# Graph attention over sparse rows: small VectorE operations moved to GpSimd, and the last two light tiles decoded together

## The diff under test

- The small operations after the layer-norm statistics (variance plus epsilon, negated mean) go from VectorE into the GpSimd stage `root`; the clamp of `rank` for tiles 2 to 7 and the row gain and diagonal of `keep` become the GpSimd stages `clamp` and `scale`; one reduction of each decode becomes the GpSimd copy `over`, and the other is done once, in `room`.
- The scores are computed negated, so that the row minimum goes through the leaky function as one more column, and the two operations `m_slope` and `neg_max` are gone.
- Tiles 7 and 8 form one decode group.
- The cell number of the light tiles no longer comes from a matmul of its own (`cell_w`, `cell_no`): it lies in the 128th row of the mask ring and of `pack_w`, put there by small DMAs that ScalarE issues at the start. The heavy tile has two weights of its own.
- Most of the flag's computation becomes the stage `room`, which stands between `bounds 5` and `rank 7`, and `flags 0` stands before the last two `elu`. The sums of `h` go out of the score rows in nine small DMAs instead of one.
- The tables of all engines are ordered anew.

```diff
-GROUPS = [(0,), (1,), (2,), (3, 4), (5, 6), (7,), (8,)]
+GROUPS = [(0,), (1,), (2,), (3, 4), (5, 6), (7, 8)]
+POOL_CLAMPS = [2, 3, 4, 5, 6, 7]
 VECTOR_ORDER  (its end)
-  keys 16, stats 10, bounds 5, rank 7, keys 17, decode 6, pick 11, elu 1, z 8, max 4, bounds 6, rank
-  8, keep 4, pick 12, z 9, elu 2, max 5, stats 11, keep 5, z 10, elu 3, max 6, stats 12, keep 6, elu
-  4, z 11, max 7, keep 7, elu 5, z 12, max 8, keep 8, elu 6, elu 7, elu 8, flags 0
+  keep 3, stats 10, keys 16, keys 17, decode 5, z 8, elu 1, max 4, bounds 5, room 0, rank 7, rank 8,
+  inv 4, keep 4, pick 11, z 9, max 5, elu 2, inv 5, keep 5, z 10, max 6, pick 12, inv 6, keep 6, elu
+  3, stats 11, elu 4, stats 12, elu 5, z 11, max 7, inv 7, keep 7, z 12, max 8, elu 6, inv 8, keep 8,
+  flags 0, elu 7, elu 8
 sync
-                sp.wait_ge(zs_ready, NCHUNK)
-                sp.wait_ge(max_ready, NTILE)
-                sp.dma_start(h_sums[:, :], zs[SPARE:P, :]).then_inc(h_sums_in, 16)
+                sp.wait_ge(max_ready, t + 1)
+                sp.dma_start(h_sums[LIST0[t]:LIST0[t + 1], :], scores_of(t, LIST0[t], LISTS[t])[SPARE:P]).then_inc(h_sums_in, 16)
 gpsimd
             def roots(j):
-                o.then(pool.tensor_tensor(root[:, es], var[:, es], power[:, 0:count], ALU.pow))
-                o.settle()
-                pool.wait_ge(less_ready, j + 1)
-                pool.tensor_tensor(shift[:, es], less_mean[:, es], root[:, es], ALU.mult).then_inc(root_ready, 1)
+                o.then(pool.tensor_scalar(shift[:, es], mv[:, es, 0], -1.0, 0.0, ALU.mult, ALU.add))
+                o.then(pool.tensor_scalar(root[:, es], mv[:, es, 1], 1.0, LN_EPS, ALU.mult, ALU.add))
+                o.settle()
+                o.then(pool.tensor_tensor(root[:, es], root[:, es], power[:, 0:count], ALU.pow))
+                o.settle()
+                pool.tensor_tensor(shift[:, es], shift[:, es], root[:, es], ALU.mult).then_inc(root_ready, 1)
+            def over_of(n):
+                T, segs = len(GROUPS[n]), 2 * SEGS[n]
+                pool.wait_ge(keys_taken, 2 * GROUPS[n][-1] + 2)
+                pool.tensor_copy(by_tile(worst[:, NKEYS + KEYS0[n] // 8:NKEYS + KEYS0[n] // 8 + T * segs], n),
+                                 keys_of(n)[:, :, 0, 7:8 * segs:8]).then_inc(over_ready, 1)
+            def clamp(t):
+                pool.wait_ge(bounds_ready, GROUP_OF[t] + 1)
+                pool.wait_ge(half_ready, 1)
+                pool.wait_ge(ranked, RANKED[max(t - 2, BY_CHUNK[-1])])
+                pool.tensor_scalar(clamped_at(t % 2, LISTS[t]), edge_half[:, 0:LISTS[t] * P], bounds[:, 1, t:t + 1], bounds[:, 0, t:t + 1],
+                                   ALU.min, ALU.max).then_inc(clamped_ready, 1)
+            def scale(t):
+                pool.wait_ge(inv_ready, t + 1)
+                o.then(pool.tensor_scalar(gain[rows, one], inv[rows, one], THR, degree[rows, one] if t else row_bounds[rows, 2:3],
+                                          ALU.is_gt, ALU.mult))
+                o.settle()
+                if t >= 2:
+                    pool.wait_ge(att_ps_ready, LAST_CHUNK[t - 2] + 1)
+                pool.tensor_scalar(diag[rows, t % 2, 0:ROWS[t]], ident[rows, 0:ROWS[t]], gain[rows, one], inv[rows, one],
+                                   ALU.mult, ALU.mult).then_inc(diag_ready, 1)
 scalar
+            for k in range(HEAVY_COLS // CELLS):
+                nc.scalar.activation(heavy_w[:, k, :], ident[:, :], ACT.Copy, scale=float((CELLS << k) // 2)).then_inc(pack_ready, 1)
+            act.wait_ge(row_filled, 5)
+            act.dma_start(pack_w[SPARE:P, :, :], cell_row[:, :, :]).then_inc(cells_in, 16)
+            act.wait_ge(pack_ready, HEAVY_COLS // CELLS + PACK + 2)
+            for slot in range(1, RING):
+                last_row = mask_ring[SPARE:P, slot, :].rearrange("p (k c) -> p k c", c=CELLS)
+                numbers = cell_no[0:2, :] if (slot - 1) % QUARTERS == 0 else cell_no[2:3, :].unsqueeze(1).to_broadcast([1, QC // CELLS, CELLS])
+                act.dma_start(last_row, numbers).then_inc(cells_in, 16)
 vector
             def row_max(t):
-                o.then(nc.vector.scalar_tensor_tensor(zs[:, edges(t)], zs[:, edges(t)], SLOPE, zs[:, edges(t)], ALU.mult, ALU.max))
-                o.settle()
-                o.then(nc.vector.tensor_scalar(m_slope[:, t:t + 1], z_m, -SLOPE, None, ALU.mult))
-                o.settle()
-                nc.vector.scalar_tensor_tensor(neg_max[:, t:t + 1], z_m, -1.0, m_slope[:, t:t + 1], ALU.mult, ALU.min).then_inc(max_ready, 1)
+                all_of = scores_of(t, LIST0[t], LISTS[t], 1)
+                nc.vector.scalar_tensor_tensor(all_of, all_of, SLOPE, all_of, ALU.mult, ALU.min).then_inc(max_ready, 1)
 tensor
             def pack(t, c):
                 wait_mask(pe, q)
+                if q == 1:
+                    pe.wait_ge(cells_in, 16 * RING)
...
-                    if c == 0:
-                        nc.tensor.matmul(bank, cell_w[:, sign, :], of_bank(cell_no[:, :], bk), start=True, stop=False)
+                    if t == 0:
+                        nc.tensor.matmul(bank, cell_w[:, :], of_bank(cell_no[:, :], bk), start=True, stop=False)
```

More of the change, by code:

```diff
@@ L103 @@
[L103 to L112, removed]
@@ L123 @@
[L123 to L128, removed]
+VECTOR_ORDER = """keys 0, keys 1, decode 0, own 0, bounds 0, keys 2, keys 3, decode 1, rank 0, keys 4, keys 5, pick 0,
+                  decode 2, bounds 1, rank 1, pick 1, bounds 2, stats 0, keys 6, pick 2, rank 2, keys 7, pick 3, pick
+                  4, stats 1, pick 5, z 0, pick 6, stats 2, keys 8, keys 9, decode 3, stats 3, stats 4, bounds 3, z 1,
+                  max 0, z 2, inv 0, keep 0, rank 3, keys 10, keys 11, rank 4, stats 5, stats 6, pick 7, z 3, pick 8,
+                  z 4, max 1, keys 12, keys 13, decode 4, inv 1, keep 1, bounds 4, z 5, stats 7, rank 5, stats 8, pick
+                  9, elu 0, keys 14, keys 15, rank 6, z 6, max 2, pick 10, inv 2, z 7, max 3, keep 2, stats 9, inv 3,
+                  keep 3, stats 10, keys 16, keys 17, decode 5, z 8, elu 1, max 4, bounds 5, room 0, rank 7, rank 8,
+                  inv 4, keep 4, pick 11, z 9, max 5, elu 2, inv 5, keep 5, z 10, max 6, pick 12, inv 6, keep 6, elu
+                  3, stats 11, elu 4, stats 12, elu 5, z 11, max 7, inv 7, keep 7, z 12, max 8, elu 6, inv 8, keep 8,
+                  flags 0, elu 7, elu 8"""
@@ new lines @@
+POOL_ORDER = """over 0, own 0, over 1, over 2, gather 0, gather 1, clamp 2, root 0, gather 2, gather 3, gather 4,
+                root 1, root 2, gather 5, over 3, gather 6, root 3, root 4, clamp 3, scale 0, clamp 4, root 5, root
+                6, gather 7, gather 8, over 4, scale 1, clamp 5, clamp 6, root 7, root 8, gather 9, finish 0, gather
+                10, scale 2, root 9, scale 3, root 10, over 5, finish 1, clamp 7, scale 4, gather 11, scale 5,
+                finish 2, gather 12, root 11, scale 6, finish 3, finish 4, root 12, finish 5, scale 7, finish 6,
+                scale 8, finish 7, finish 8"""
@@ L131, in in_order @@
+SYNC_ORDER = """load 1, load 2, load 3, load 4, load 5, load 6, load 7, load 8, sums 0, sums 1, sums 2, store 0,
+                sums 3, store 1, sums 4, sums 5, sums 6, store 2, store 3, store 4, store 5, sums 7, sums 8, store
+                6, store 7, store 8"""
 def in_order(table, stages):
@@ L197, in build @@
         cand = sb("cand", [P, 3 * MAX_KEYS])
-        rest = sb("rest", [P, MAX_KEYS])
+        worst = sb("worst", [P, NKEYS + NKEYS // 8])
         top = sb("top", [P, NTILE, MAX_SLOTS])
@@ L458, in edges, with scores_of, least_of, clamped_at @@
             return cols(LIST0[t], LISTS[t])
-        def clamped_at(i, count):
-            return clamped[:, i * count * P:(i + 1) * count * P]
+        def scores_of(t, first, count, and_least=0):
+            return zs[:, first * P + t:(first + count) * P + t + and_least]
+        def least_of(t):
+            return zs[:, LIST0[t + 1] * P + t:LIST0[t + 1] * P + t + 1]
+        def clamped_at(i, count, pitch=RANK_COLS):
+            return clamped[:, i * pitch:i * pitch + count * P]
         def ranks_of(t, first, count):
@@ L573, in _ @@
                                    channel_multiplier=-1).then_inc(tri_ready, 1)
+            o.then(pool.memset(worst[:, :], 0.0))
             pool.memset(sides[:, :, :, :], 0.0).then_inc(edges_ready, 1)
@@ L630, in finish @@
                 pool.tensor_tensor(out_sb[rows, t, :], pos[rows, b, :], expu[rows, b, :], ALU.add).then_inc(out_ready, 1)
-            in_order(POOL_ORDER, {"own": own_rest, "mask": make_mask, "gather": gather, "root": roots, "finish": finish})
+            in_order(POOL_ORDER, {"own": own_rest, "gather": gather, "root": roots, "over": over_of, "clamp": clamp, "scale": scale,
+                                  "finish": finish})
         @block_ctx.scalar
@@ L813, in decode @@
                 keys = keys_of(n)
```

(38 more changed lines are left out.)

205 lines of the change are left out of this document (97 added, 108 removed).

## What the kernel has to compute

```python
h = jnp.maximum(_layernorm(x), 0.0)          # (8192, 128)
g = h @ W                                    # (8192, 128)
e = leaky_relu((g @ a_src)[:, None] + (g @ a_dst)[None, :], 0.2)
valid = (adj > 0) & (g.sum(axis=1) != 0)[None, :]
att = where(valid, softmax(where(valid, e, NEG), axis=1), 0.0)
L = valid.sum(axis=1)
attention = where(att >= 1e-4, att, 0.0) * L[:, None]
attention = where((att.max(axis=1) > 1e-4)[:, None], attention, 0.0)
out = x + elu(g + attention @ g)
```

## Baseline

| what | before |
|---|---|
| median of 3 runs | 180.19 us |
| profiled execution, its own time | 180.69 us |
| its span (core 7, the slowest; the cores span 171.7 to 178.1) | 178.1 us |
| granted TensorE clock, core 7, mean | 0.811 |
| busy: TensorE / VectorE / ScalarE / GpSimd | 116.2 / 120.7 / 116.1 / 76.7 us |
| DMA engines | busy until about 130 us (29 of 40 slices), 38.11 MB |
| VectorE in the last 18.1 us | 4.67 us busy |

### Its profile

How to read it: one execution, slowest core, us unless ns; L and a number is a source line. 1 busy time by engine, 2 the same in 40 slices (tenths; PEclk the granted TensorE clock), 3 DMA queues, 4 the chain that set the end, 5 groups by cost and what they waited for, 6 DMA issues and landing times.

```text
span 178.1 us, 2366 instructions; the slowest of 8 cores (171.7 to 178.1 us)
## 1 busy us (share of the span) xinstructions
PE 116.2 (65%) x546; PEld 61.7 (35%) x546; DVE 120.7 (68%) x592; ACT 116.1 (65%) x173; POOL 76.7 (43%) x131
## 2 busy tenths in 40 slices
PE   0075863867996757264949839689848777887500
PEld 0020221244432232032325415546445665556300
DVE  0058889988679551158995949998797899763060
ACT  6407536799877873299499988799638455862300
POOL 8893006343106878700447820488131667411110
PEclk9999997557658586758796996979996999996855
DMA  5699999999999999999999999511000010001000
GB/s 197 170 311 333 358 347 328 335 352 317 327 359 337 323 340 319 358 304 337 344 348 338 327 322 339 212 41 29 7 0 0 29 28 27 19 26 24 14 22 14
DMA packets 7772, 38.11 MB, mean 214 GB/s; under 512 B 1723, under 2 KB 2877, under 8 KB 3530
## 3 DMA queue, kind: packets, MB, share of 16 engines
q1 hardware_dynamic: 6506, 35.81, 58.9%
q0 software_dynamic: 1248, 2.11, 4.9%
HBM read 37.82 MB, written 0.52 MB: 215 GB/s over the span
## 4 chain that ended last, share of the span: by engine, by line
DVE 32%; DMA 26%; issue 14%; PE 9%; ACT 6%; SPq 4%; another core or an unknown queue 3%; POOL 3%; DVEq 0%; ACTq 0%; POOLq 0%
DMA adj_ring<-adj 26%; DVE V L806 4%; ACT mask_ring L646 3%; DVE work L938 3%; DVE bn L923 3%; DVE work L947 3%; PE bank L1158 2%; SPq L482 2%; PE bank L1231 2%; DVE top L836 1%; DVE mv L926 1%; PE bank L1260 1%; POOL work L612 1%; PE bank L1254 1%
## 5 line engine op out<-in xcount | busy, mean ns | idle before, releaser
L646 ACT ACTIVATE mask_ring<-adj_ring,neg_half 128x2048 bf16<-128x2048 int32 x33 | 65.6, 1995 | 20.8 <-DMA adj_ring<-adj 17.9
L1158 PE MATMUL bank<-mask_ring,pack_w 128*128 128x512 bf16 x132 | 50.4, 517 | 12.3 <-ACT mask_ring L646 9.9
L612 POOL DMA_INDIRECT work<-x,idx x39 | 40.1, 1027 | 33.2 <-DVE idx L917 22.1
L1158 PEld LDWEIGHTS bank<-mask_ring,pack_w 128*128 128x128 bf16 x132 | 12.5, 116 | 36.7 <-issue 19.4
L621 POOL TENSOR_TENSOR root<-var,power 128x3 f32<-128x3 f32 (+2 forms) x13 | 11.4, 876 | 29.6 <-DVE var L930 29.4
L669 ACT ACTIVATE work<-work,less_mean,root 128x128 f32<-128x128 f32 x39 | 16.2, 481 | 7.8 <-POOL less_mean L624 7.7
L806 DVE MAX8 V<-bank 128x8 f32<-128x64 f32 (+2 forms) x72 | 15.6, 281 | 4.4 <-issue 4.0
L1231 PE MATMUL bank<-xT,w_z 128*128 128x384 f32 (+2 forms) x26 | 16.1, 713 | 0.4 <-issue 0.4
L1241 PE MATMUL bank<-diag,work 127*128 127x127 f32 (+2 forms) x78 | 12.2, 295 | 2.1 <-DVE work L960 1.5
L938 DVE TENSOR_SCALAR_CACHE_REDUCE work<-bank,s_own 128x384 f32<-128x384 f32 (+2 forms) x13 | 8.0, 613 | 8.0 <-remote 5.7
L1241 PEld LDWEIGHTS bank<-diag,work 127*128 127x128 f32 x78 | 11.5, 212 | 5.3 <-issue 2.4
(11 more groups left out here) (155 smaller groups left out, 211.9 us busy)
## 6 DMA issues: line engine op xcount, KB each, us to landing
adj_ring<-adj SPq DMA_DIRECT2D x32, 1024.0 KB, 23.0
adj_ring<-adj_heavy SPq DMA_DIRECT2D x1, 1024.0 KB
work<-x,idx POOLq DMA_INDIRECT x39, 7.1
x_own<-x_rows SPq DMA_DIRECT2D x1, 576.0 KB, 18.1
out<-x_own SPq DMA_DIRECT2D x7, 63.5 KB
w_sb<-w SPq DMA_DIRECT2D x1, 64.0 KB, 4.7
out<-x_own SPq DMA_DIRECT2D x1, 59.0 KB
a_sb<-a SPq DMA_DIRECT2D x2, 0.5 KB, 6.3
```

The lines of the kernel that those rows point to most:

```text
L612: pool.indirect_dma_start(out=G[:, e, :], out_offset=None, in_=x[:, :], in_offset=bass.IndirectOffsetOnAxis(ap=idx[:, e:e + 1], axis=0), b ...
L646: nc.scalar.activation(mask_ring[:, q % RING, :], adj_ring[:, q % RING, :], ACT.Sign, bias=neg_half[:, 0:1]).then_inc(act_mask, 1)
L1158: last = nc.tensor.matmul(bank, pack_w[:, c * (QC // CELLS) + k, :], of_bank(mask_ring[:, q % RING, k * CELLS:(k + 1) * CELLS], bk), start ...
```

## Forecast, written ahead of the run

The adjacency stream was taken to end near 130 us unchanged, with only the some 48 us after it open to shortening: 180.2 - 3 (after the last masks) - 2 (end) - 1 (earlier keys) = 174.2 us, between 170.5 and 178.3.

## Measured

The kernel now needs 1.2% less time.

The changed kernel took 177.66 us (176.13 to 178.0, 4 runs) against 180.44 us for the kernel before (179.2 to 183.68, 4 runs): a ratio of 0.9877 with a 95% interval of 0.9834 to 0.992. Measured again on another chip it took 176.6 us (11 runs), ratio 0.992 (0.988 to 0.996). It is about 1% faster, where 3.4% were forecast.

The account below looks back on a forecast made before the run.

Parts of the forecast that it names:

- the stretch after the last masks: VectorE, busy 15.82 of 18 us before the last gather: shorter decode and moved operations, less added costs, net about 3 us.
- The end: After the last elu: with flags 0 ahead of the last two elu, about 2 us of 3.3 are saved.
- The flag's reductions: VectorE after the last masks: they come into this stretch and cost about 2 us.
- what leaves VectorE there comes off the path: After the last masks VectorE, busy 15.82 of 18 us, holds the last gather, so work removed there shortens the time.
- The common decode: Tiles 7 and 8 decoded together on VectorE take a little over one 3.5 us decode; about 2.5 us go.
- GpSimd's share: Operations moved off VectorE, with two dropped from the row maximum, save 3 us; longer root stage adds about 0.5 us.
- The forecast's slow case: ScalarE's masks fall behind, or GpSimd's stages delay last gathers and diagonals 7 us or more: about 182.5 us; slower 0.08.
- Earlier last keys: Dropping the cell-number matmuls, 8.9 us of TensorE mostly under the stream, brings 1 us at most by earlier last keys.
- The stream: Adjacency loads end near 130 us; the change neither shortens nor delays them, only the some 48 us after.

## Afterwards

### Why the prediction was right in direction and wrong in size

The forecast was 174.2 us, as 3 us saved in the stretch after the last masks, 2 us at the end and 1 us by earlier keys. The changed kernel took 177.66 us against 180.44 on one chip (ratio 0.9877) and 176.6 us on another (ratio 0.992).

**The main cause of what was measured.** The earlier place of the flag's computation saves about as much of the longest span as the rest of the change costs. With the flag's two stages put back behind the last elu and all else kept, the kernel took 179.47 us, 0.7% more than the kernel before (interval 0.3 to 1.1% more); with them in their new place it took 176.6 us, 0.8% less. The longest span is 177.5 us in the first case, 174.8 us in the second and 174.8 us in the kernel before. The rest of the gain, 1.2 us, lies outside the spans: the time exceeds the longest span by 3.0 us in the kernel before and by 1.7 to 1.8 us in every kernel that has the other parts of the change. Where that comes from stays open.

**The end: right, and somewhat larger.** The flag's reductions ran alone after the last elu. The forecast was 2 us of 3.3; the stretch from the last elu to the end of the span went from 8.9 to 6.3 us. With the flag's place alone undone it is 3.5 us longer again, and the time 2.7 us longer by the ratios.

**The step that failed: "what leaves VectorE there comes off the path".** The work did leave, but not where it was counted. In the medians over the cores VectorE was busy for 15.5 us of the 18 us after the last mask, against 15.8 before, and for 6.4 us of the next 14 us, against 11.8, where it became idle time. From the last mask to the last elu, 40.9 us before, the changed kernel takes 44.9 us, though the forecast had it 4 us shorter. A busy share of 15.82 in 18 us said that VectorE had much to do there; it did not say which of its operations the last gathers waited for. These operations came later: tile 7's neighbour numbers 4.9 us, tile 8's 4.6 us. Two things pushed them back:

- The common decode. It is as long as forecast: 4.3 us for two tiles where each took 3.6. But tile 7's rank, list search and pick, which the kernel before had half done ahead of the last keys, now all stand behind it. Tile 7's numbers were ready 4.3 us after the last keys before, and 11.5 us after. Each tile's gathers take 3.9 us on GpSimd one after another, so a late first list makes both late: tile 7's scores went from 27.0 to 33.7 us after the last mask, while those of tile 6 came 1.5 us sooner. With the order of the kernel before behind the lists, decoding apart took 176.26 us (ratio 0.9882 to the kernel before) and together 179.77 us (1.0081). In the changed kernel's own tables the price is smaller and not clear of zero: apart took 175.61 us (ratio 0.9842, against 0.992 and 0.9877 of the changed kernel), with the last elu 0.9 us sooner.
- The flag's reductions. They were put down at 2 us and take 2.5 us of VectorE between the last decode and the last two ranks. With them behind the elu of tile 5 the last elu came 1.3 us sooner, with them at the very end 1.5 us; in the first case the time, 177.09 us (ratio 0.9935), did not fall.

In the changed kernel's own tables these two account for 2.2 to 2.4 of the 4.0 us, if their effects add up. About 0.5 us more, an estimate, goes with TensorE's granted clock, 0.87 in the 38 us after the last mask against 0.96 before: cores at 0.96 in both kernels still differ by about 3.5 us at the last elu. The rest was not separated. The last list alone is not the bound: with tile 8's list straight behind tile 7's its numbers came 4.2 us sooner and the last elu 0.4 us.

**GpSimd's share: the saving did not come.** The forecast counted the moved operations, with the two dropped from the row maximum, as 3 us off the path, against 0.5 us of latency. With the operations behind the statistics and the row gain and diagonal put back on VectorE the kernel took 177.65 us (ratio 0.998, 0.6 to 1.0% above the changed kernel, with intervals that just touch), and the last elu came 45.0 us after the last mask, as with them on GpSimd (44.9). What VectorE saved before the last keys was lost behind the last scores: a row gain of one column took 693 ns there in the mean against 194 ns on VectorE, a diagonal 485 against 345. The Trainium skill, GPSIMD Engine Reference, in its opening, calls GpSimd the wrong choice for ordinary elementwise arithmetic, with VectorE roughly twice as fast. The trace agrees in direction; by these rows the ratio is 1.4 for the diagonal and 3.6 for the single column. The forecast's slow case, stages between gathers that delay the last gathers and diagonals by 7 us or more in all, did not come in full, though the diagonals can be hit: with the order of the kernel before behind the lists, tile 5's diagonal stood on GpSimd behind the last gathers, and TensorE idled for 2.3 us (tiles apart) or 4.6 us (together) ahead of the product that needs it. The 182.5 us of that case is not worked out; 7 us on top of 174.2 would be 181.2.

**Earlier last keys: the number came by luck.** The keys of the last tile end 5.5 us after the last mask instead of 7.8. This was put at 1 us and credited to the matmuls of cell numbers. But with tiles 7 and 8 decoded apart, and the matmuls gone all the same, they end at 7.4 us. So nearly all of the 2.3 us comes only with the common decode, as tile 7's decode then no longer stands ahead of the last keys, and it is paid back in tile 7's list. With the small operations back on VectorE and the common decode kept the keys end at 6.3 us.

**The stream.** The forecast let it end near 130 us in both kernels. The loads end sooner, near 114 us: in the profiled core of before, the DMA share is 0.99 from 108 to 112 us, 0.42 from 112 to 116 and 0.13 from 116 to 120. ScalarE's last mask follows at 126.4 us. That both kernels are alike there held (the last mask at 122.4 and 121.5 us in the medians), so the step did no harm to the sum.

**What stays open.** The 1.2 us outside the spans, and about 1 us of the 4.0 us at the last elu. With the tiles apart and the order of the kernel before behind the lists, the last elu still stands 44.6 us after the last mask, 3.7 us later than before. The product with tile 5's diagonal started 3.2 us later there than before on the core that was read (147.76 against 144.60 us), 2.3 us of it as TensorE's idle time until the diagonal came out of GpSimd's queue. No run put that diagonal ahead of the last gathers, so its share of the time is not measured. An attempt to bring the last two chunks ahead of the sums in all tables stalled VectorE for 6.4 us on TensorE and took 180.68 us, so it showed nothing of the cause.

### What to carry to other kernels

Before crediting relief on a busy engine, name the operation on it that starts the longest chain on other engines, and ask when that operation comes, not how much work stands around it. Merging two stages saves their fixed part but lets the first wait for the second: where the first feeds a slow serial stage (here 3.9 us of gathers for each tile), that wait can cost more than the merge gives. A small stage that moves to another engine takes its place in that engine's queue as well: behind a run of gathers it comes late, however short it is. A check that is off the main result belongs where its engine is idle and its last step is hidden; ahead of the last lists it put the last elu off by 1.3 to 1.5 us, behind the last elu it lengthened the end by 3.5 us.

### What the runs showed that was not expected

- The time lies above the longest span by 2.1 to 4.0 us in the runs of the kernel before and by 1.7 to 1.9 us in those of every kernel with the change, whatever its tables. Comparing spans alone would have called the changed kernel and the one before equal (174.8 us both).
- Seven small DMAs that ScalarE issues take 4.76 us of its queue at the start and its first mask starts at 10.91 us instead of 5.91, while the last mask ends no later (121.5 against 122.4 us). In the changed kernel's timeline:

```profile
6.04 4.76 ACTq L684 DMA_DIRECT2D mask_ring<-cell_no  x7
10.91 2.00 ACT L691 ACTIVATE mask_ring<-adj_ring,neg_half 128x2048 bf16<-128x2048 int32 x1 [6.71 <-issue]
```

- The order of a few entries in the engines' tables moved the time by 2.7% without a change of any operation: with the tiles apart 176.26 us (ratio 0.9882) against 180.68 us (1.0148).
